# Count table: the mark for pairs of nodes without an edge is made by GpSimd, chunk by chunk

## What was changed

The operation of VectorE is gone. GpSimd does two operations for each of the 7 chunks of a block: one compares the counts in `crow` with zero and multiplies by minus 1e30, into one of two new buffers `no_count`; the other adds that buffer to the chunk of `lnrow`. The store of the row waits for all 7 chunks. On GpSimd the chunks of a block stand before the diagonal operations of the next one.

```diff
@@ -365,6 +365,7 @@
         hot_key = [sb(f"hot_key{p}", [EP, FIXED, KEYS[0] + KEYS[1]], BF16) for p in range(2)]
         hot_place = [sb(f"hot_place{p}", [EP, 2, FIXED, 128], BF16) for p in range(2)]
         dtile = [sb(f"dtile{p}", [T, T]) for p in range(DIAGS)]
+        no_count = [sb(f"no_count{p}", [T, C4]) for p in range(2)]
         deg_parts = sb("deg_parts", [T, NT, NC])
         win = [ps(f"win{k}", [T, 2, 512]) for k in range(2)]
         turn = [ps(f"turn{k}", [T, C4]) for k in range(2)]
@@ -381,7 +382,7 @@
         turn_ready = sem("turn_ready")
         crow_made = sem("crow_made")
         bank_read = sem("bank_read")
-        bias_made = sem("bias_made")
+        bias_made, none_found = sem("bias_made"), sem("none_found")
         whole_out = sem("whole_out")
         whole_home = sem("whole_home")
         bias_out = [sem(f"bias_out{p}") for p in range(2)]
@@ -434,7 +435,7 @@
                     sp.dma_start(G["counts16_dram"][q, :, :], blk16[q % 2][:, :, :].rearrange("p t d -> p (t d)")).then_inc(counts16_out[q % 2], 16)
 
                 def bias_home(b):
-                    sp.wait_ge(bias_made, b + 1)
+                    sp.wait_ge(bias_made, NC * (b + 1))
                     sp.dma_start(G["bias_dram"][b, :, :], lnrow[b % 2][:, :]).then_inc(bias_out[b % 2], 16)
                 for s in range(RING - 1):
                     fetch(s)
@@ -499,11 +500,6 @@
                         dve.reg_add(done, done, 1)
                         dve.reg_add(free[p], done, 0)
 
-                def masked(b):
-                    here = lnrow[b % 2][0:T, :]
-                    dve.wait_ge(bank_read, NC * (b + 1))
-                    dve.scalar_tensor_tensor(out=here, in0=here, scalar=-NO_EDGE, in1=here, op0=ALU.mult, op1=ALU.min
-                                             ).then_inc(bias_made, 1)
                 norm.scales(dve, G["dve_chain"])
                 m = G["dve_chain"]
                 chain(dve, m, dve.tensor_copy(groups[:, 1:], ranges[0:1, :].rearrange("a (p c) -> a p c", c=3)[:, :, 2]))
@@ -516,15 +512,12 @@
                     b, k = pair_at(s)
                     if s + 1 < PAIRS:
                         hots(s + 1)
-                    if k == 0 and b >= 2:
-                        masked(b - 2)
                     for q, c in sums_at(b, k):
                         a, z = CHUNKS[c]
                         dve.wait_ge(part_filled, NC * q + c + 1)
                         if q:
                             dve.wait_ge(part_added, NC * (q - 1) + c + 1)
                         dve.tensor_tensor(sums[:, a:z], sums[:, a:z], acc[(NC * q + c) % 2][:, 0:z - a], ALU.add).then_inc(part_added, 1)
-                masked(NT - 1)
                 dve.tensor_reduce(G["deg"][:, :], deg_parts[:, :, :], AX.X, ALU.add)
 
             @block.tensor
@@ -628,7 +621,22 @@
 
             @block.gpsimd
             def _(pool):
+                def masked(b):
+                    for c in range(NC):
+                        a, z = CHUNKS[c]
+                        unit = NC * b + c
+                        here, none = lnrow[b % 2][0:T, a:z], no_count[unit % 2][:, 0:z - a]
+                        pool.wait_ge(crow_made, unit + 1)
+                        if unit >= 2:
+                            pool.wait_ge(bias_made, unit - 1)
+                        pool.tensor_scalar(none, crow[b % 3][:, a:z], 0.0, NO_EDGE, ALU.is_equal, ALU.mult).then_inc(none_found, 1)
+                        pool.wait_ge(none_found, unit + 1)
+                        pool.wait_ge(bank_read, unit + 1)
+                        pool.tensor_tensor(here, here, none, ALU.add).then_inc(bias_made, 1)
+
                 for b in range(NT):
+                    if b:
+                        masked(b - 1)
                     pool.wait_ge(win_read, 2 * SLOTS * (b + 1))
                     if b >= DIAGS:
                         before = b - DIAGS
@@ -638,6 +646,7 @@
                     pool.tensor_tensor(one, blk[b % 2][:, b, :], ident[0:T, 0:T], ALU.mult).then_inc(diag_ready, 1)
                     pool.wait_ge(diag_ready, 2 * b + 1)
                     pool.tensor_tensor(one, ident[0:T, 0:T], one, ALU.subtract).then_inc(diag_ready, 1)
+                masked(NT - 1)
 
 
 class Banks:
```

## What the kernel has to compute

```python
scores = jnp.sum(Q[dst] * K[src], axis=-1) * scale
seg_max = jax.ops.segment_max(scores, dst, num_segments=n)
e = jnp.exp(scores - seg_max[dst])
seg_sum = jax.ops.segment_sum(e, dst, num_segments=n)
attn = e / seg_sum[dst]
messages = jax.ops.segment_sum(attn[:, None] * V[src], dst, num_segments=n)
```

## The kernel as it stood

| | before |
|---|---|
| median of 3 runs | 2836.7 us (2834.01 to 2844.15) |
| profiled execution, its own time | 2835.18 us |
| span in the profile | 2833.4 us |
| busy over the span: TensorE / VectorE / ScalarE / GpSimd | 2478.2 / 2358.7 / 1999.1 / 206.3 us |
| masks on VectorE (line 505) | 25, of 3401 to 3415 ns, the first at 90.4 us, the last at 519.8 us |
| first operation of the next stage | 528.8 us |

### Profiler output for the unedited kernel

One profiled execution on the slowest core, in us unless ns is written; L12 is line 12 of the kernel. 1 busy time (PEld: TensorE's weight loads), 2 busy tenths in 40 slices (PEclk: granted clock), 3 DMA queues, 4 the chain that ended last, 5 costly groups with the idle time before them and its releaser, 6 DMA issues. The chain is left out here.

```text
span 2833.4 us, 60587 instructions
## 1 busy us (share of the span) xinstructions
PE 2478.2 (87%) x19440; PEld 2068.7 (73%) x19440; DVE 2358.7 (83%) x5020; ACT 1999.1 (71%) x4096; POOL 206.3 (7%) x491
## 2 busy tenths in 40 slices
PE   1989999784888887888882999999999999999998
PEld 1666676564666665666672899979997899978997
DVE  6999999545899998999968788878887888878887
ACT  4777777403688887888873777767777677767775
POOL 1000000000000000000000111111110111111110
PEclk9999999976799998899996999999999999999999
DMA  3333333661233326323311433333332433333333
GB/s 77 104 143 143 143 142 134 260 203 47 71 114 115 114 103 191 111 96 114 115 51 46 157 141 140 118 118 138 138 136 94 142 136 136 114 119 137 136 136 91
DMA packets 87373, 351.52 MB, mean 124 GB/s; under 512 B 47668, under 2 KB 59776, under 8 KB 60152
## 3 DMA queue, kind: packets, MB, share of 16 engines
q1 hardware_dynamic: 86625, 347.97, 34.7%
q0 software_dynamic: 512, 0.52, 0.1%
HBM read 281.15 MB, written 67.30 MB: 123 GB/s over the span
## 5 line engine op out<-in xcount | busy, mean ns | idle before, releaser
L1981 ACT ACTIVATE awcol<-aturned 125x500 fp32r<-125x500 f32 (+2 forms) x652 | 373.6, 573 | 283.6 <-PE aturned L1862 280.6
L2091 DVE TENSOR_TENSOR awcol<-aturned,awcol 125x500 fp32r<-125x500 f32 (+2 forms) x652 | 427.2, 655 | 107.6 <-ACT awcol L1981 104.6
L1874 PE MATMUL asum<-awcol,vals_high 125*128 125x500 f32 (+1 forms) x1300 | 473.0, 384 | 0.3
L1425 PE MATMUL gturned<-ident,grow 125*125 125x125 f32 x2500 | 407.5, 304 | 3.8 <-ACT grow L1335 3.8
L1874 PE MATMUL asum<-awcol,vals_low 125*128 125x256 f32 x1300 | 403.7, 319 | 0.0
L1425 PEld LDWEIGHTS gturned<-ident,grow 125*125 125x125 f32 x2500 | 330.4, 203 | 82.0 <-issue 77.6
L1262 DVE CUSTOM_DVE_ANT_0 grow<-grow,bias 125x3125 f32<-125x3125 f32 x100 | 341.7, 3417 | 25.7 <-DMA bias<-bias_dram 11.1
L1335 ACT ACTIVATE grow<-grow,neg 125x3125 f32<-125x3125 f32 x100 | 290.4, 2904 | 95.5 <-DVE neg L1265 95.4
L1253 DVE SCALAR_TENSOR_TENSOR grow<-line,a_dst 125x3125 f32<-125x3125 f32 x100 | 347.6, 3476 | 11.1 <-PE gturned L1425 10.4
L1375 PE MATMUL gparts<-gwcol,h_mem 125*32 125x125 f32 x5000 | 244.3, 290 | 108.9 <-ACT gwcol L1348 108.9
L1348 ACT ACTIVATE gwcol<-gturned 125x1000 f32<-125x1000 f32 x300 | 281.2, 1001 | 14.9 <-PE gturned L1425 14.8
(11 more groups left out here) (325 smaller groups left out, 4759.8 us busy)
## 6 DMA issues: line engine op xcount, KB each, us to landing
abias<-bias_dram SPq DMA_DIRECT2D x100, 1562.5 KB, 6.5
bias<-bias_dram SPq DMA_DIRECT2D x50, 1562.5 KB, 6.6
bias_dram<-lnrow SPq DMA_DIRECT2D x25, 1562.5 KB, 5.2
counts_dram<-pair SPq DMA_DIRECT2D x13, 1562.5 KB, 5.6
pair<-counts_dram SPq DMA_DIRECT2D x13, 1562.5 KB, 16.8
line<-lines_dram SPq DMA_DIRECT2D x4, 1367.2 KB
fixed<-by_edge SPq DMA_DIRECT2D x250, 4.0 KB, 1.7
agg<-counts_dram SPq DMA_DIRECT2D x2, 1367.2 KB
```

The costliest lines, as they stand in the source:

```text
L1425: last = pe.transpose(bank[q % RING][:, j // 4, j % 4 * T:(j % 4 + 1) * T], row[n % RING][:, t * T:(t + 1) * T], ident[0:T, 0:T])
L1874: last = pe.matmul(sum_ps[e][:, 0:n_cols], left[:, t, :], buffer[:, j * wide:j * wide + n_cols], start=(t == 0 and n == 0), stop=(t == NT ...
L1981: act.activation(operand(P, e, u, 0), turned(P, e, u), ACT.Copy).then_inc(high_copied, 1)
L2091: dve.tensor_tensor(operand(P, e, u, 1), turned(P, e, u), operand(P, e, u, 0).bitcast(FP32), ALU.subtract).then_inc(low_made, 1)
```

## Expected

VectorE was taken to pace the count stage, TensorE close behind. 2837 us plus 52 to 90 over 25 blocks minus 3 at the end gave 2886 to 2924; predicted 2895 us, range 2790 to 2955.

## Measured

The edit cost 4.9% of the run time.

| | before | changed |
|---|---|---|
| median | 2837.7 us (2834.0 to 2844.2, 4 runs) | 2977.8 us (2976.1 to 2979.8, 4 runs) |
| ratio | | 1.0491, 95% interval 1.0471 to 1.0512 |
| span in the profile | 2833.4 us | 2975.7 us |
| stores of a row of logarithms, first to last | 95.2 to 523.2 us | 99.1 to 671.1 us |
| one block, that is a 24th of it | 17.83 us | 23.83 us |

The kernel is 5% slower. All of it lies in the count stage: 24 steps of 6.0 us make 144 us, the first store comes 3.9 us later, and the rest of the kernel takes 5.5 us less. The sum, 142.4 us, is the difference of the spans (142.3 us).

A forecast was written before the change was run, and what follows sets the result against it.

The forecast's parts named there:

- VectorE paced the stage, and the mask lay on that pace: Count stage: VectorE, busy 94.7 of 100 us, sets the 17.9 us block; the mask's 3.42 us leaves it, 85 us over 25 blocks.
- The floor forecast for that case: Count stage: the block can fall to TensorE's 16.4 us, the kernel then ending near 2796 us.
- GpSimd's work costs VectorE time, and the price grows with the width: Count stage: 0.18 us of VectorE time lost per 125 two-input elements; add 4.5 us a block, compare 2.3 to 4.5.
- The rival: Count stage: mostly fixed price per GpSimd operation, 14 cost 2.5 us, kernel near 2796 us; faster had chance 0.22.
- VectorE's block with that price: 20 to 21.5 us: Count stage: 13.6 us own work plus 6 to 7.7 and a few tenths of waits, 2.1 to 3.6 us over 17.9.
- The end of the stage: After the last block: gains some 3 us, since only the last chunk is then left to GpSimd.

The follow-up runs named there:

- Idle additions: Kernel before, mask still on VectorE, plus seven two-input GpSimd additions a block on tiles of their own: 2941.4 us, ratio 1.0393.
- idle compares: Kernel before, mask still on VectorE, plus seven one-input GpSimd compare-and-multiply operations a block on tiles of their own: 2892.2 us, ratio 1.0219.

## Looking back

### Why the prediction had the direction and not the size

The kernel became 140 us slower, 2977.8 us, where 2895 us with a range up to 2955 us had been forecast.

**Main cause.** GpSimd's own time became the pace of the count stage. Its 14 operations (7 compares, 7 additions) and the diagonal pair take 21.8 us for a block with hardly anything beside them (seen at the end of the stage, from 649.3 to 671.1 us), against 17.8 us that a whole block took before; stretched by VectorE's work beside them it is 23.8 us. 24 steps of 6.0 us are the loss. That it is GpSimd was shown from both sides: with half of VectorE's hot keys taken away the kernel still took 2966.5 us, with GpSimd busy 94.7 of 100 us; and with work taken from GpSimd alone it became faster, 2936.0 us without the multiply in its compare and 2855.6 us with the additions only.

**VectorE paced the stage, and the mask lay on that pace.** Forecast: VectorE's busy time made the block of 17.9 us. Right: with the mask on no engine a block fell from 17.8 to 16.1 us and TensorE became full (98.9 us in 100), for 2801.4 us. The floor forecast for that case was 16.4 us and 2796 us.

**GpSimd's work costs VectorE time, and the price grows with the width.** Right, as a price for the block. From two 125-wide operations of GpSimd that stretched eight hot_key operations of VectorE (its one-hot keys) from 1.79 to 2.14 us the prediction took 0.18 us for each 125 elements of an addition, 4.5 us a block. Idle additions on GpSimd, for which nobody waited, cost 4.3 us a block (108 us). The rival, a fixed price for each operation, would have made it 1.3 us. For the compares 2.3 to 4.5 us had been taken; idle compares cost 2.4 us a block (58 us).

**VectorE's block with that price: 20 to 21.5 us.** Short by a little. With GpSimd's compare kept and only its multiply left out, VectorE was full and a block took 22.1 us. Own work of 13.6 us leaves 8.5 us of hindrance, where 7 to 9 had been added up and then 15% let off for what falls on sums and waits, which gave 6 to 7.7. The idle additions and the idle compares add up to only 6.7 us. A difference between them and the changed kernel is the mask: in both idle runs it was still on VectorE, 3.4 us of each block, its length was mostly 3.40 us as before (median), so GpSimd's work beside it cost VectorE next to nothing, and GpSimd's additions were themselves held up there. The changed kernel has no such stretch. How much of the 1.8 us this explains was not tried. The limit by itself makes 2936 us, above the 2895 us of the forecast and inside its range.

**The step that failed: GpSimd's own time was never added up.** The prediction priced GpSimd's 14 operations for each block only by what it takes from VectorE, and compared the block with VectorE and TensorE alone. The kernel before showed two-input operations of 125 columns at 0.41 and 0.53 us. Widened in proportion, four additions of 500 and three of 375 would have been 10 to 13 us, and the compares were still to come; the additions are about 7.7 us (1.24 us and 0.84 to 0.97 us each). The compare, for which no row stood, takes 1.88 us for 500 columns and 1.48 for 375, 12 us a block, although it reads a single tile. With the steps between operations and the diagonal pair that is the 21.8 us. Of the changed kernel's 140 us, about 37 are an estimate of what this costs beyond VectorE's limit of 22.1 us a block: without the multiply the kernel took 103 us more than before. It is an estimate because the shorter compare may also keep VectorE out for less.

**The end of the stage.** Wrong as well. A gain of 3 us had been forecast, since only the last chunk would be left for GpSimd. GpSimd, which set the pace, was a whole block behind: it ended 26.8 us after the last logarithm was written.

What each engine takes from the other depends on what stands beside what. Two idle additions of 375 columns, 1.78 us together, stretched eight hot_key operations by 1.29 us; compares that ran beside eight of them all the time stretched them by 0.62 us; sums of 500 columns took 0.67 us before and 0.66 in the changed kernel; and beside a mask a 125-wide addition of GpSimd took 3.50 us in place of 0.4 to 0.5. The Trainium skill, "SBUF — State Buffer", section "Who interferes with whom", states that VectorE and GpSimd share one pair of ports, that a VectorE operation needs it in a 2-port mode, or with two inputs in SBUF against a GpSimd operation that reads SBUF, and that whoever issues first has it for the whole instruction. The held-up addition beside the mask, which has two inputs in SBUF, agrees with it. The sizes at the hot keys do not quite: 1.29 us for 1.78 us of additions and 0.62 us for 2.40 us of compares are only a part of GpSimd's recorded time. Which mode the hot_key operations run in no run shows, and for their price the measurement decides.

### What to carry to other kernels

When work moves to an idle engine, first add up what that engine will take for one turn of the loop, its steps between operations too, and set it against the present turn; only then ask what it takes from its neighbours. Work given to GpSimd beside a VectorE that was already full cost twice here: 3.4 us of VectorE's mask became 21 us of GpSimd's and, even where GpSimd was not the limit, 4 to 8.5 us of hindrance a block. Taking the mask from every engine was worth only 1.8 us a block, so with the rest of the kernel as it was no place for it could have brought more.

### What the runs showed of the hardware that was not expected

- GpSimd's compare with a multiply on 125 x 500 float32 took 1.88 us, without the multiply 1.46 us, and an addition of two such tiles 1.24 us. The time of an operation with one input went by its arithmetic: 0.42 us for one more step.
- What the kernel lost did not go by how long GpSimd was busy: 0.61 us on average for each idle addition (107.6 us over 175) and 0.33 us for each idle compare (58.4 us over 175), which took half as long again.
- VectorE's mask held up GpSimd's additions and was hardly held up by them: 3.40 us (median) with idle additions on GpSimd, 3.41 before, while a 125-wide addition beside a mask took 3.50 us.
- With the mask on no engine the count stage was 39.8 us shorter, yet the rest of the kernel took 2315.1 and not 2304.6 us. In a stretch of 500 us that begins 300 us behind the stage the granted clock was 0.88 against 0.92 before. TensorE had been busier ahead of it, 98.9 against 91.6 us from 200 to 300 us; that the one caused the other was not tried.
